# Row maxima joined on GpSimd, turned a unit later; weights split on GpSimd; tail buffers reordered

**Profile.** How to read it: one execution, slowest core, us unless ns; L and a number is a source line. 1 busy time by engine, 2 the same in 40 slices (tenths; PEclk the granted TensorE clock), 3 DMA queues, 4 the chain that set the end, 5 groups by cost and what they waited for, 6 DMA issues and landing times.

```text
span 150.4 us, 4447 instructions; the slowest of 8 cores (148.1 to 150.4 us)
## 1 busy us (share of the span) xinstructions
PE 132.9 (88%) x1822; PEld 96.2 (64%) x1822; DVE 119.4 (79%) x239; ACT 98.1 (65%) x186; POOL 25.6 (17%) x35
## 2 busy tenths in 40 slices
PE   7969989888889888888899998898999999999950
PEld 5313645555456455555565655676899999999940
DVE  5089978999999999999999999852277776466872
ACT  3455447999998999989789868989543661322100
POOL 7916400311330331130000100010010100001001
PEclk9999968999999999999999999999999999999998
DMA  4661449153333300000000000000000000000000
GB/s 92 157 153 52 110 116 198 41 173 107 80 127 102 105 5 1 4 1 5 0 5 3 4 1 5 0 5 4 0 0 2 4 0 0 0 4 0 35 2 35
DMA packets 6211, 6.54 MB, mean 43 GB/s; under 512 B 1648, under 2 KB 4208, under 8 KB 6192
## 3 DMA queue, kind: packets, MB, share of 16 engines
q1 hardware_dynamic: 5408, 5.87, 14.6%
q10 hardware_dynamic: 784, 0.40, 1.4%
HBM read 4.20 MB, written 0.26 MB: 30 GB/s over the span
## 4 chain that ended last, share of the span: by engine, by line
PE 46%; ACT 20%; issue 15%; DVE 14%; DMA 2%; POOL 1%; POOLq 1%; DVEq 0%; ACTq 0%
ACT probs L765 15%; DVE maxima L864 10%; PE psO L536 6%; PE wide L518 6%; PE psO L663 5%; PE wide L621 5%; PE wide L622 4%; PE wide L623 4%; PE psO L454 4%; PE wide L492 4%; PE psM L518 2%; DMA KX<-k_parts 2%; ACT w_hi L762 2%; PE psO L460 1%; ACT oT_sb L774 1%
## 5 line engine op out<-in xcount | busy, mean ns | idle before, releaser
L864 DVE TENSOR_REDUCE maxima<-wide 128x2 f32<-128x1024 f32 x64 | 75.3, 1209 | 2.8 <-PE wide L492 2.3
L765 ACT ACTIVATE probs<-wide 128x512 f32<-128x512 f32 x74 | 42.9, 602 | 7.9 <-PE psM L518 4.8
L536 PE MATMUL psO<-probs,VX 128*32 128x128 f32 x1024 | 40.2, 278 | 0.9 <-ACT oT_sb L774 0.5
L518 PE MATMUL wide<-QX,KX 32*128 32x256 f32 x180 | 31.3, 325 | 5.1 <-ACT probs L765 3.1
L492 PE MATMUL wide<-KX,QX 32*128 32x512 f32 x128 | 32.1, 501 | 2.1 <-DVE KX L853 1.2
L536 PEld LDWEIGHTS psO<-probs,VX 128*32 128x32 f32 x1024 | 24.4, 109 | 10.6 <-ACT probs L765 3.0
L518 PEld LDWEIGHTS wide<-QX,KX 32*128 32x128 f32 x180 | 19.0, 184 | 15.3 <-ACT probs L765 10.0
L765 ACT ACTIVATE probs<-psM 128x512 f32<-128x512 f32 x38 | 22.9, 602 | 2.5 <-PE wide L518 2.0
L833 ACT ACTIVATE silu_sb<-wide 128x512 f32<-128x512 f32 x16 | 9.6, 598 | 18.7 <-PE wide L623 18.5
L518 PE MATMUL psM<-QX,KX 32*128 32x256 f32 x76 | 19.1, 331 | 2.8 <-ACT probs L765 2.0
L621 PE MATMUL wide<-x1T_hi,w_hi 128*128 128x256 f32 x64 | 19.7, 307 | 0.0
(11 more groups left out here) (120 smaller groups left out, 138.4 us busy)
## 6 DMA issues: line engine op xcount, KB each, us to landing
w_in<-w SPq DMA_DIRECT2D x8, 256.0 KB, 3.1
w_sb<-w SPq DMA_DIRECT2D x8, 128.0 KB, 3.5
KX<-k_parts SPq DMA_DIRECT2D x3, 256.0 KB, 3.7
xT_sb<-xT SPq DMA_DIRECT2D x2, 256.0 KB, 3.0
QX<-turned_max SPq DMA_DIRECT2D x32, 1.0 KB
QX<-q_parts SPq DMA_DIRECT2D x3, 128.0 KB, 2.5
KX<-k_parts ACTq DMA_DIRECT2D x2, 128.0 KB, 2.5
xres_sb<-xres SPq DMA_DIRECT2D x1, 256.0 KB, 3.8
```

Of the source, the lines that this page charges most:

```text
L518: last = nc.tensor.matmul(score_bank(n, head)[:, k * G:(k + 1) * G], KX[rows, at, keys], QX[rows, at, g * G:(g + 1) * G], start=True, stop ...
L536: last = nc.tensor.matmul(psO[at:at + VCOLS, pg % 2 * P:(pg % 2 + 1) * P], VX[:, j * KT + k, 2 * pair + head, :], probs[:, n % PBUF, head ...
L765: nc.scalar.activation(probs[:, n % PBUF, head * KT:(head + 1) * KT].rearrange("p h t -> p (h t)"), score_bank(n, head), ACT.Exp, scale=SC ...
L864: nc.vector.tensor_reduce(maxima[:, pg % 2, half, :, tile], wide[max_buffer("maxima", m)][:, :].rearrange("p (h k) -> p h k", h=2), AX_X, ...
```

**Starting point.**

- median of 3 runs: 153.92 us (152.54 to 161.34)
- profiled execution: 152.42 us
- its span on the slowest core: 150.4 us
- TensorE busy: 132.9 us (88%)
- VectorE busy: 119.4 us (79%)
- ScalarE busy: 98.1 us (65%)
- GpSimd busy: 25.6 us (17%)
- chain that ended last, by engine: TensorE 46%, ScalarE 20%, issue 15%, VectorE 14%

**Reference program.**

```python
qkv = einsum('bse,ef->bsf', x, w_qkv)          # 16 heads of 8
scores = einsum('bhsd,bhtd->bhst', q, k) * D ** -0.5
attn = softmax(scores, axis=-1)
x = layernorm(x + einsum('bse,ef->bsf', attn_times_v, w_out))
logits = einsum('bsh,eh->bse', x, router_w)    # 8 experts, the best 2 are kept
h13 = einsum('bsh,ehi->bsei', x, w13)
y = einsum('bsei,eih->bseh', silu(gate) * up, w2)
x = layernorm(x + sum_of_the_two_weighted_experts(y))
```

**Modification.** GpSimd joins the maxima, in four small instructions per pair group, each for one query tile and one head, and makes the high part of the weights ahead of the low one, from the third pair group on. VectorE's turn comes after the first maximum of the next pair group. The first join stands between GpSimd's second and third low part of queries and keys. The tail takes its buffers in the order early, third, late (by the last two fills for the maxima), and its scores wait accordingly.

```diff
+WEIGHTS_BEHIND = 2
 def tail_buffer(n):
-    return (n - TAIL + len(MAX_FILLS)) % MAX_BUFFERS if n < TAIL + MAX_BUFFERS else MAX_BUFFERS if n == TAIL + MAX_BUFFERS else tail_buffer(n - BUFFERS)
+    early, late = (max_buffer(*fill) for fill in MAX_FILLS[-MAX_BUFFERS:])
+    return (early, MAX_BUFFERS, late)[(n - TAIL) % BUFFERS]
...
-            def low_weights(e):
+            def split_weights(e):
+                pool.wait_ge(experts_in[e], 2 * 16)
+                nc.gpsimd.tensor_copy(w13_hi[:, e, :], w13_in[:, e % WBUF, :]).then_inc(w_high, 1)
                 pool.wait_ge(w_high, e + 1)
                 nc.gpsimd.tensor_tensor(w13_lo[:, e, :], w13_in[:, e % WBUF, :], w13_hi[:, e, :].bitcast(F32), ALU.subtract).then_inc(w_split, 1)
...
+            def join_max(pg):
+                pool.wait_ge(max_done, (pg + 1) * UNITS)
+                if pg == 0:
+                    pool.wait_ge(row_max_cleared, 1)
+                need(pool, max_turned, pg - 1)
+                for t in range(GT):
+                    for head in range(2):
+                        last = nc.gpsimd.tensor_scalar(row_max[:, pg % 2, t, head:head + 1], maxima[:, pg % 2, 0, head, t:t + 1],
+                                                       maxima[:, pg % 2, 1, head, t:t + 1], None, ALU.max)
+                last.then_inc(row_max_ready, 1)
             for i in range(LATE_PARTS):
                 low_part(i)
-            for e in range(NX):
-                low_weights(e)
+                if i == 1:
+                    join_max(0)
+            for pg in range(1, PGS):
+                join_max(pg)
+                if WEIGHTS_BEHIND <= pg < WEIGHTS_BEHIND + NX:
+                    split_weights(pg - WEIGHTS_BEHIND)
...
-                elif n < TAIL + MAX_BUFFERS:
-                    kind, last_fill = MAX_FILLS[n - TAIL - MAX_BUFFERS]
+                elif n == TAIL + 1:
+                    pe.wait_ge(exp_done, exp_count(TAIL - 1) - (1 if single_of(TAIL - 1, 1) == 0 else 0))
+                elif n < TAIL + BUFFERS:
+                    kind, last_fill = MAX_FILLS[(n - TAIL) // 2 - MAX_BUFFERS]
...
-            def high_weights(e):
-                act.wait_ge(experts_in[e], 2 * 16)
-                nc.scalar.copy(w13_hi[:, e, :], w13_in[:, e % WBUF, :]).then_inc(w_high, 1)
...
-                if n % 4 == 0 and 0 < n // 4 <= NX:
-                    high_weights(n // 4 - 1)
...
             def find_max(m):
+                if v == 0:
+                    need(dve, row_max_ready, pg - 1)
...
-            def join_max(pg):
-                dve.wait_ge(max_done, (pg + 1) * UNITS)
-                need(dve, max_turned, pg - 1)
-                nc.vector.tensor_reduce(row_max[:, pg % 2].rearrange("p t c -> p c t")[:, 0:2], maxima[:, pg % 2].rearrange("p f h t -> p h t f"),
-                                        AX_X, ALU.max).then_inc(row_max_ready, 1)
...
-                    if m == UNITS - 1:
-                        dve.wait_ge(row_max_cleared, 1)
-                    if m % UNITS == UNITS - 1:
-                        join_max(m // UNITS)
-                        turn_max(m // UNITS)
+                    if m % UNITS == 0 and m > 0:
+                        turn_max(m // UNITS - 1)
+                    if m == ENTRIES - 1:
+                        turn_max(PGS - 1)
```

**Forecast.** VectorE's search for the row maxima was taken to bound the kernel from about 20 to 96 us. Sum: 2.8 + 0.3 - 0.9 = 2.2 us gained, 151.7 us from 153.92 us, range 149.5 to 153.9 us.

**After the run.** Slower: a run takes 3.1% more time than it did.

The changed kernel took 158.33 us (median of 10 runs, 155.95 to 165.43), the kernel before 152.33 us (median of 10). The ratio is 1.0311, with a 95% interval of 1.0233 to 1.0388: slower. The ratio leaves out executions in which one die was disturbed, the medians are of all runs: by the medians the change lost 6.0 us, 3.9%. The profiled execution took 154.52 us, the shortest of all; its slowest core has a span of 152.4 us and a mean granted clock of 0.961. In nine of the ten timed executions the slowest core's clock was 0.94 or less, so the trace shows a mild case.

The account below looks back on a forecast made before the run.

Parts of the forecast that it names:

- The tail: End of the kernel: the second score need no longer wait for the last maximum; ScalarE nearly full, so 0.3 us gained.
- The start: Before the first products: GpSimd's first join and the shift's turn in the queue delay the keys' transfer into KX; 0.9 us lost.
- The middle: About 20 to 96 us: joins leave VectorE, 2.6 us work and 0.6 us idle; 2.8 of 3.2 us counted as gained.
- The strongest way to the other side: Score and exponential alternate no faster than today, so the middle gains nothing and the start loses 0.9 us or more; 154.9 us.

**Why the prediction was wrong.**

The main cause: in the tail TensorE waited 1.6 us for the normalised tokens, because GpSimd made their inverse root only behind its last join of maxima and VectorE's norm stood behind the turn that waited for that join; after the wait TensorE's granted clock fell to half on some of the cores, two of eight in the profiled execution. With that wait taken away, the changed kernel took 153.45 us instead of 158.33 us, and with zeros multiplied in the wait, which leaves the delay and keeps the clock, 154.57 us.

- **The tail, forecast as 0.3 us gained: the step that failed.** I looked only at the buffers' order and at ScalarE, and followed no wait through GpSimd's queue. In the trace GpSimd kept to the order of its program: the root's input was there at 82.9 us and GpSimd sat idle for 3.75 us just ahead of the last join, yet the root, which stands behind the loop of joins, ran only at 95.37 us, where it had been done at 84.7 us before. The join, which I moved to another engine in the sum without its duration there, takes 1.03 us instead of 0.17 us, and at the very end nothing hides it: VectorE waited 1.16 us for it and 0.43 us for the root; no run took away one of the two alone. The new order of the buffers also let TensorE be done with its scores at 95.85 us, ahead of the norm, where it had been busy up to the transpose before; how much of the wait is owed to that was not tried. By the medians the tail lost 4.9 us instead of gaining 0.3 us.
- **The clock, not in the sum at all.** It was 1.00 in the middle and the tail of every core before, and I took it for given. The clock's fall is 3.8 of the 4.9 us by the medians; it is the difference that the zeros in the wait made. The Trainium skill's page "TensorE: Matmul & The Clock Gate", section "Part 1: The HAM clock gate (the "warmup" mystery)", says that the gate lets pulses through by how busy TensorE has been lately, with a half and a full level. The trace agrees in part: 0.50 after a stretch with 1.10 and 1.28 us of work in 2 us each, 1.00 where the zeros filled it. Six cores with the same wait kept 1.00, one of them with 0.50 us of work in 2 us, so what decides which core falls stays open.
- **The start, forecast as 0.9 us lost: mechanism and delay right, price too small.** The first join ahead of GpSimd's low part of the keys, and the shift ahead of the keys in the queue, made the transfer into KX start 1.01 us later. With the first pair group put back alone the kernel took 156.13 us, 2.2 us less by the medians and not clear of noise by the ratios; with the tail's wait gone as well the start was worth 2.35 us, and there the ratios' intervals are apart. Beside the delay more cores fell to half clock there, seven of eight instead of two; that this makes up the rest of the price was not tried.
- **The middle, forecast as 2.8 us gained: the right way, and less.** The forecast is 0.2 us for each of 14 pairs, so 2.4 us for 12. From the fourth to the last join 12 pairs took 61.91 us on the slowest core instead of 64.15 us, 2.2 us less, and 1.4 to 2.0 us less on the others. A cost that I had not seen is in it: the shift, turned later, arrives late, and TensorE waits 0.3 to 1.1 us for it on each core between 30 and 92 us, where it never waited before. With zeros in the tail's wait, and with only the first pair group put back, one such wait came to 1.3 to 1.6 us on five cores of the two profiled executions; the clock fell to half behind it, and on these cores the 12 pairs took 64.0 to 64.3 us, so there the gain was gone.
- **The strongest way to the other side** was named as a middle that gains nothing. It gained; the loss came from the tail, which that sentence did not mention. Its sum is off by a tenth: 0.9 us on 153.92 us make 154.8 us, not 154.9 us. With start and tail both mended the kernel took 151.10 us, 1.4 us less than the 152.54 us of the kernel before, so the gain in the middle is real and was paid away at the two ends.
- **The base of the sum.** 153.92 us was the median of three runs; the median of ten is 152.33 us, so 1.6 us of the forecast time were in its base. The same 2.2 us from there would have been 150.1 us.

**What to carry to other kernels.**

Before work is moved to an idle engine, read what stands behind it in that engine's program: a small instruction that others need early may end up behind a loop that lasts to the end of the stage. Hidden latency in a loop shows at its last turn, so cost the last turn by itself. And follow TensorE: a wait of 1.6 us cost 4.9 us here by the medians, most of it through the clock, so a gap that cannot be closed may be worth filling with products that nobody reads.

**What the runs showed of the hardware.**

- The same wait of 1.6 us on all eight cores left the clock at 1.00 on six of them and at half on two in the profiled execution; with only the first pair group put back it was half on seven.
- Thirteen bf16 products of 128x256 zeros, 1.59 us, in that wait kept the clock at 1.00 on all eight cores of the profiled execution.
- A GpSimd instruction on one element per partition takes 281 ns in this row of four, against 165 ns for VectorE's whole join. The Trainium skill's page "GPSIMD Engine Reference", section "3.1 Elementwise — side-by-side cycle accounting", says that an instruction passes two software dispatch hops there, against one for VectorE. No run here takes the two apart.
- GpSimd's added work did not slow VectorE's search: 1210 ns for one search instruction after, 1209 ns before. On GpSimd the copy for the high part took 609 ns, on ScalarE 621 ns.
